# Attention's transfers and VectorE steps reordered, and experts that add straight into the output

## The edit

In attention, SyncE issues the store of the parts before the maxima's rows of the same slot; ScalarE makes the second part after group 1 in place of group 2; on VectorE the norm of the tile after next goes behind the second maximum, and taking v goes behind the sixth. In the experts' stage the residual is stored into the output itself, the indirect adds go to it with a bounds check that skips the indices of unused slots, and the DRAM copy, its zeroed spare rows and the last copy are gone.

```diff
@@ SyncE, banded_attention, slot
+                if b == 1 and has_tile(t, k, 2):
+                    sp.wait_ge(got[p], 96 * (t + 1))
+                    sp.sem_inc(held, 1)
+                    save(i + 2, p)
                 if has_next_unit(t, k):
                     max_rows(u + 1, 1 - b, p if b == 0 else 1 - p)
                 if b == 1 and has_tile(t, k, 1):
                     load_ctx(i + 1, 1 - p)
-                if b == 1 and has_tile(t, k, 2):
-                    sp.wait_ge(got[p], 96 * (t + 1))
-                    sp.sem_inc(held, 1)
-                    save(i + 2, p)
@@ ScalarE, slot
-                    if n in (0, 2) and b == 1 and has_tile(t, k, 2):
+                    if n in (0, 1) and b == 1 and has_tile(t, k, 2):
                         if n == 0:
                             act.wait_ge(saved[1 - p], 32 * (t + p + 1))
-                        part(i + 2, n // 2)
+                        part(i + 2, n)
@@ VectorE, slot
-                if b == 0 and has_tile(t, k, 1):
-                    take_v(i + 1, 1 - p)
-                if b == 0 and has_tile(t, k, 2):
-                    norm(i + 2)
                 if has_next_unit(t, k):
                     for n in range(6):
                         maximum(u + 1, n)
+                        if n == 1 and b == 0 and has_tile(t, k, 2):
+                            norm(i + 2)
                         if n == 3 and b == 0 and has_tile(t, k, 2):
                             normalise(i + 2)
                 if b == 1 and (not isinstance(t, int) or i >= 1):
                     add(i - 1)
+                if b == 0 and has_tile(t, k, 1):
+                    take_v(i + 1, 1 - p)
@@ SyncE, experts
-                sp.dma_start(acc[part * n * P:(part + 1) * n * P, :].rearrange("(n p) d -> p n d", p=P),
+                sp.dma_start(out[part * n * P:(part + 1) * n * P, :].rearrange("(n p) d -> p n d", p=P),
                              X[:, part * n:(part + 1) * n, :]).then_inc(acc_out, 16)
...
-            for h in range(2):
-                sp.dma_start(acc[TOKENS + h * CAP:TOKENS + (h + 1) * CAP, :], zrow[:, 0:HID]).then_inc(pad_out, 16)
...
-            sp.dma_start(out, acc[0:TOKENS, :]).then_inc(final, 16)
-            sp.wait_ge(final, 16)
@@ GpSimd, experts, scatter (the second add has the same form)
-                nc.gpsimd.indirect_dma_start(acc, bass.IndirectOffsetOnAxis(ap=odd[:, q:q + 1], axis=0),
-                                             Y[(2 * q + 1) % RING][:, :], None, compute_op=ALU.add
-                                             ).then_inc(added[1], 16)
+                nc.gpsimd.indirect_dma_start(out, bass.IndirectOffsetOnAxis(ap=odd[:, q:q + 1], axis=0),
+                                             Y[(2 * q + 1) % RING][:, :], None, bounds_check=TOKENS - 1,
+                                             oob_is_err=False, compute_op=ALU.add).then_inc(added[1], 16)
```

More of the change, by code:

```diff
@@ L1586, in experts @@
         rows = nc.dram_tensor("e_rows", [TOKENS + CAP, ROW], F32, kind="Internal").ap()
-        acc = nc.dram_tensor("e_acc", [TOKENS + 2 * CAP, HID], F32, kind="Internal").ap()
         lists = nc.dram_tensor("e_lists", [NEW, CAP], F32, kind="Internal").ap()
@@ L1637, in experts @@
         added = [sem(f"e_added{h}") for h in range(2)]
-        final = sem("e_final")
         block = ctx.enter_context(nc.Block())
@@ L1687, in _ @@
                 sp.wait_ge(added[h], 16 * PAIRS)
-            sp.dma_start(out, acc[0:TOKENS, :]).then_inc(final, 16)
-            sp.wait_ge(final, 16)
-            sp.wait_ge(pad_out, 48)
+            sp.wait_ge(pad_out, 16)
             sp.wait_ge(acc_out, 32)
@@ L2074, in _ @@
             pool.wait_ge(acc_out, 32)
-            pool.wait_ge(pad_out, 48)
+            pool.wait_ge(pad_out, 16)
             def fetch(e):
@@ L2090, in scatter @@
                 pool.wait_ge(odd_s, q + 1)
-                nc.gpsimd.indirect_dma_start(acc, bass.IndirectOffsetOnAxis(ap=odd[:, q:q + 1], axis=0),
-                                             Y[(2 * q + 1) % RING][:, :], None, compute_op=ALU.add
-                                             ).then_inc(added[1], 16)
+                nc.gpsimd.indirect_dma_start(out, bass.IndirectOffsetOnAxis(ap=odd[:, q:q + 1], axis=0),
+                                             Y[(2 * q + 1) % RING][:, :], None, bounds_check=TOKENS - 1,
+                                             oob_is_err=False, compute_op=ALU.add).then_inc(added[1], 16)
                 pool.wait_ge(sum_s, q + 1)
-                nc.gpsimd.indirect_dma_start(acc, bass.IndirectOffsetOnAxis(ap=index[:, 2 * q:2 * q + 1], axis=0),
-                                             Y[2 * q % RING][:, :], None, compute_op=ALU.add
-                                             ).then_inc(added[0], 16)
+                nc.gpsimd.indirect_dma_start(out, bass.IndirectOffsetOnAxis(ap=index[:, 2 * q:2 * q + 1], axis=0),
+                                             Y[2 * q % RING][:, :], None, bounds_check=TOKENS - 1,
+                                             oob_is_err=False, compute_op=ALU.add).then_inc(added[0], 16)
             for e in range(AHEAD):
```

## What the kernel has to compute

```python
# banded attention, mask = layernorm(x), n = 64 sequences, t = 256 channels as positions
q, k, v = jnp.split(x @ w_in.T + b_in, 3, axis=-1)      # 8 heads of 8
scores = jnp.einsum('bqhd,bkhd->bhqk', q, k) / jnp.sqrt(d)
scores = jnp.where(jnp.abs(idx[:, None] - idx[None, :]) <= 64, scores, neg)
o = jnp.einsum('bhqk,bkhd->bqhd', jax.nn.softmax(scores, axis=-1), v)
y = jax.nn.relu(transpose(o @ w_out.T + b_out)) * encodings
out = jnp.einsum('nit,io->not', y, w_ct) + b_ct[None, :, None]
...
# experts: each takes its first 96 tokens in order
h = jax.nn.silu(g) * u
out = jnp.einsum('eci,ehi->ech', h, down_proj)
final = jnp.zeros_like(x).at[tok].add(y * w[:, None])
# and the layer's output is x + final
```

## The kernel as it stood

| | before |
|---|---|
| time, median of 3 runs | 1905.67 us (1899.33 to 1917.31) |
| the profiled execution's own time | 1910.93 us |
| its span | 1909.1 us |
| granted TensorE clock, mean | 0.884 |
| PE busy | 1473.7 us (77%) |
| DVE busy | 1184.2 us (62%) |
| ACT busy | 853.2 us (45%) |
| POOL busy | 416.9 us (22%) |
| PE busy, 1400 to 1450 us (attention) | 43.48 of 50 us, clock 0.91 |
| POOL busy, 1800 to 1850 us (experts) | 38.30 of 50 us |

### Profiler output for the unedited kernel

The page is one execution under the profiler, slowest core; times in us unless marked ns, Lnnn a source line. Parts: engine busy times, 40 slices in busy tenths (PEclk is TensorE's granted clock), DMA queues, the critical chain, the costliest instruction groups (busy, mean ns, idle before and its releaser), DMA issues. The chain is left out here.

```text
span 1909.1 us, 49324 instructions
## 1 busy us (share of the span) xinstructions
PE 1473.7 (77%) x17813; PEld 999.1 (52%) x17813; DVE 1184.2 (62%) x2846; ACT 853.2 (45%) x1881; POOL 416.9 (22%) x582
## 2 busy tenths in 40 slices
PE   3899999999999846888888888888788846504762
PEld 2677777777777733444444444444444424303551
DVE  4877888778877533655555555565555537894331
ACT  4566656666566312544454444444454423201110
POOL 1212221121211111212122122221122100004774
PEclk9999999999999977999999998999998965556776
DMA  4000000000000011222222222222222151105775
GB/s 138 2 3 3 3 2 3 2 3 3 2 3 3 3 30 58 74 73 72 72 72 70 59 64 61 72 72 72 72 72 65 48 175 53 49 0 122 161 160 129
DMA packets 81758, 105.07 MB, mean 55 GB/s; under 512 B 14320, under 2 KB 75024, under 8 KB 76816
## 3 DMA queue, kind: packets, MB, share of 16 engines
q1 hardware_dynamic: 73936, 92.75, 16.1%
q0 software_dynamic: 7680, 10.33, 3.3%
HBM read 75.45 MB, written 31.00 MB: 56 GB/s over the span
## 5 line engine op out<-in xcount | busy, mean ns | idle before, releaser
L1266 ACT ACTIVATE b_PT<-b_bS 128x384 f32<-128x384 f32 x512 | 243.0, 488 | 397.5 <-PE b_bS L1170 393.6
L1368 DVE TENSOR_REDUCE b_nm<-b_bM 128x2 f32<-128x384 f32 x512 | 263.5, 551 | 60.5 <-PE b_bM L1147 45.0
L1142 PE MATMUL b_bM<-b_band,b_identb 128*128 128x384 bf16 x512 | 187.6, 366 | 103.6 <-DVE b_nm L1368 58.8
L1165 PE MATMUL b_bS<-b_band,b_identb 128*128 128x384 bf16 x512 | 178.1, 348 | 37.0 <-ACT b_PT L1266 18.7
L1147 PE MATMUL b_bM<-b_KS,b_QS 72*128 72x192 bf16 x1024 | 186.4, 267 | 0.0
L1170 PE MATMUL b_bS<-b_QS,b_KS 128*128 128x192 bf16 x1024 | 175.8, 255 | 0.0
L644 DVE SCALAR_TENSOR_TENSOR a_y<-a_zp,a_cw,a_y 128x256 f32<-128x256 f32 x336 | 143.4, 486 | 32.3 <-ACT a_zp L445 31.1
L1142 PEld LDWEIGHTS b_bM<-b_band,b_identb 128*128 128x128 bf16 x512 | 52.5, 103 | 183.6 <-DVE b_nm L1368 110.9
L1183 PE MATMUL b_bO<-b_PT,b_VA 128*32 128x192 f32 x2048 | 137.3, 340 | 4.2 <-ACT b_PT L1266 0.5
L1377 DVE LOAD_MASK_SELECT b_den<-b_bO x64 | 0.9, 14 | 218.3 <-PE b_bO L1183 218.3
L1147 PEld LDWEIGHTS b_bM<-b_KS,b_QS 72*128 72x128 bf16 x1024 | 109.3, 107 | 45.3 <-issue 15.5
(11 more groups left out here) (208 smaller groups left out, 3079.7 us busy)
## 6 DMA issues: line engine op xcount, KB each, us to landing
b_KS<-b_scratch SPq DMA_DIRECT2D x96, 192.0 KB
b_QS<-b_scratch SPq DMA_DIRECT2D x96, 192.0 KB
b_scratch<-b_parts SPq DMA_DIRECT2D x64, 192.0 KB, 2.3
e_wgu<-in_w_gu SPq DMA_DIRECT2D x48, 192.0 KB, 3.2
e_rows<-e_hw SPq DMA_DIRECT2D x32, 152.0 KB, 1.8
e_wdn<-in_w_dn SPq DMA_DIRECT2D x48, 96.0 KB, 3.6
b_ctx<-in_ctx SPq DMA_DIRECT2D x32, 128.0 KB, 2.1
e_acc<-x_residual SPq DMA_DIRECT2D x2, 2048.0 KB
```

What stands on the lines that cost most here:

```text
L1142: nc.tensor.matmul(o[:, 0:2 * SPAN].rearrange("p (h k) -> p h k", h=2), identb[:, :], band[:, qt:qt + 1, :].to_broadcast([P, 2, SPAN]), st ...
L1165: nc.tensor.matmul(o[:, 0:2 * SPAN].rearrange("p (h k) -> p h k", h=2), identb[:, :], band[:, kt:kt + 1, :].to_broadcast([P, 2, SPAN]), st ...
L1266: nc.scalar.activation(PT[n % 4][:, :, :].rearrange("p h t -> p (h t)"), bS[n % 2][:, 0:2 * SPAN], ACT.Exp).then_inc(exp_s, 1)
L1368: nc.vector.tensor_reduce(nm[:, qt, 2 * hp:2 * hp + 2], bM[n % 2][:, 0:2 * SPAN].rearrange("p (h k) -> p h k", h=2), AX.X, ALU.max, negate ...
```

## Timing with the edit

Faster: a run takes 3.9% less time than it did.

The changed kernel takes 1832.24 us (1831.81 to 1832.87, 4 runs) against 1905.38 us (1899.33 to 1917.31): ratio 0.9609, 95% interval 0.957 to 0.9649. That is 73 us less; I had forecast 44 us less, with 1838 us as the low end of the range. The profiled execution took 1831.81 us.

What follows compares the result with a forecast made beforehand. In attention TensorE was taken as nearly full, but stalled once a tile for the stacked loads. Gains of 24 + 16 + 13 = 53 us, less 9, gave 44 us: 1862 us, between 1838 and 1890.

Steps and rivals of the forecast that it cites:

- The loads' wait: Attention: with the store first, nearly all of TensorE's once-a-tile wait for stacked loads goes; 20 to 30 us, 24 summed.
- VectorE's two steps: Attention: v and the norm moved behind the first maximum free up to 1.1 us a tile; half counted, 16 us.
- The clock: Attention: busier TensorE may get less clock, and the maxima's rows queue behind the store; 9 us taken back.
- The end: Experts' end: the 16 us after the last add are mostly the copy to the output; 13 us off.
- The rival that I named: Experts: bounds check doubles GpSimd's 1.41 us for 48 adds, 68 us back, 1930 us; slower by over 1%: chance 0.04.

## Review

### Why the prediction was wrong

The direction was right. The kernel gained 73 us where 44 were forecast, because in attention the term for VectorE was too small and the term for the clock had the wrong sign; the terms for the loads' wait and for the end were too large, and made up for part of it.

**The main cause.** The change shortened TensorE's waits in attention on two paths at once, and with them went its low clock: together 72 of the 74.8 us by which attention got shorter in the profiled executions. A tile of attention (two slots, b = 0 and b = 1, one for each of its units) had two nearly equal limits: TensorE's own order of work, with its waits for VectorE, and the path from the store of the parts over their stacked loads to the next maxima. The change lifts both. With the store put back behind the maxima's rows (and the second part with it) the kernel takes 1910.0 us, so the other moves alone bring nothing; with VectorE's order put back alone it takes 1874.0 us; with both in, 1832.2. TensorE's short waits had also kept lowering its clock: stretches at 1.2 GHz touched 19 of the 55 slots measured before, 7 with VectorE's order put back, 16 with the store put back, and none in the changed kernel.

**The loads' wait, forecast 24 us.** I took TensorE's whole wait for the stacked loads as gained, 1.2 us a tile. That step failed too, and if the number looks near, it is luck. With all but VectorE's order the kernel gained 33 us. Of these 4 are the experts' and 7 ScalarE's second part, which has little to do with the loads: it was taken out of the way of the next exponentials. Of the other 22 the wait itself gives only about 4. At full clock the slot with b = 1 took 10.97 us before and 10.83 with the store first and the second part still late: TensorE's wait for the loads went from 0.52 us to nothing in it, but its waits for VectorE grew from 0.16 to 0.52 us. The other 18 us are stretches at 1.2 GHz that went. Nor was all of the 24 us in the loop: 6 of them lie in the first tiles, ahead of 764 us, and are still there.

But the store's place is worth far more beside VectorE's new order. A wait shows by how much the later of two paths is late, not how close the other one is. In one tile of the kernel before, the store left 13.34 us ahead of the maxima that needed it, and the slot beside it took 13.43 us. When that slot became 1.13 us shorter and the store stayed late, the next slot became 1.27 us longer at full clock.

**VectorE's two steps, forecast 16 us.** This step failed. I had read 1.1 us a tile, 33 us in all, and then took half, on the argument that VectorE has to do the work later in the same unit anyway. But it has room there: TensorE waited about 1.4 us once a tile for a maximum that stood behind v and the norm, and with these two moved behind it no wait for a maximum is above 0.6 us. The slot fell from 13.43 to 12.30 us at full clock, 1.13 us, the whole amount. Putting the order back cost 41.7 us: 35 for the wait and 7 for the clock.

**The clock, forecast as a loss.** This step failed by the most. I took 9 us back for a fuller TensorE and for the maxima's rows, which now queue behind the store. The second hardly counted: TensorE's wait for these rows went from 0.53 to 0.58 us. Of the first the sign was wrong. Between 800 and 1400 us the granted clock was 0.95 before and 1.00 after, with TensorE busier. The low stretches followed its waits: in one tile it waited 2.31 us for the loads, and from 1 us later ran 3.4 us at 1.2 GHz without a gap. By the slots with and without such a stretch this cost 0.82 us a tile, 25 us, which the change gave back. It was also shown by itself: in the kernel with the store put back, 12 more matmuls in TensorE's wait brought the clock from 0.95 to 1.00 and the time from 1910.0 to 1881.1 us. The Trainium skill, "TensorE: Matmul & The Clock Gate", section "HAM oscillation — how this bites in real kernels", describes a kernel that waits for its DMA at every step of its loop and starts the next step on the slow clock each time. The traces here agree in part. There the waits are about 3 to 5 us; here waits of 1.3 to 1.5 us for VectorE and of 1.8 to 3.8 us for the loads stood in front of the stretches at 1.2 GHz or around their start, and before the change such a stretch lay in 17 of 27 slots with b = 0 and not in each. The Trainium skill's remedy in that section is a loop reordered so that TensorE does more of its work before it waits for the DMA, and stays on the fast clock; here the new order shortened the waits themselves.

**The end, forecast 13 us.** Measured 4.3 us, by putting the experts' stage back alone (1836.5 us). The 15.2 us copy is gone, but from the last add to the end only 9.4 us were saved, and the adds' chain grew by 5.1 us, since with the bounds check an add starts 0.5 us later behind the landing it waits for (the check alone on the old target cost 7.0 us). The rival that I named, a check that doubles GpSimd's time for an add, did not come: it stayed at 1.41 to 1.48 us.

In sum: forecast 24 + 16 + 13 - 9 = 44; by the slots at either clock 12 + 35 + 25 in attention, and 4 for the experts, 76 against a measured 73 by the medians and 79 in the two profiled executions, from which the slots are taken. The 12 are 7 for ScalarE's second part and 4 to 5 for the loads' wait.

### What to carry to other kernels

Where a wait is short, ask how long the path is that it waits for, and compare it with the work beside it. Two limits as close as 13.34 and 13.43 us have to be lifted together; either move alone may measure as nothing, as one here did. Nor is a wait that goes all gained: part of it may come back as waits for another engine, as 0.36 of 0.52 us did here. And count a short wait of TensorE in a loop at more than its length: look in the profile at whether the granted clock falls behind it, and what the next matmuls take.

### What the runs showed of the hardware

TensorE's clock fell to 1.2 GHz in or after waits of 1.3 to 3.8 us, in a stretch (800 to 1400 us) of which it was busy for 496 to 510 of 600 us. It did so in some tiles and not in others with the same wait of 1.45 us: in the kernel with VectorE's order put back, 7 slots of 27 were touched, in the kernel before 17 of 27. Adding 1.5 us of otherwise useless matmuls in the wait for the loads saved 0.94 us of a tile.

An indirect add with a bounds check took GpSimd no longer (1.46 us) and landed as soon (3.4 us in the median). But the next add, which waited for that landing, started 0.76 us or more behind it where it had started 0.27 us behind it; over 24 pairs GpSimd's idle time grew by 7.1 us, and the kernel by 7.0. As the landings did not change, the skipped rows are not the reason. With the check one more instruction, a MOVE of 29 ns, stands in GpSimd's queue before each add; that it is what costs the 0.5 us was not shown.

In the changed kernel nothing is recorded between the landing of the last add (about 3.4 us after its start, 1823 us) and the end of the span at 1830.0. Before, the copy landed 15.2 us after its issue at 1892.72, about 1.2 us ahead of the end. Why the end is 6 us longer without the copy is open.
